# Where a recurrent layer's steps stand among an expert stage's steps: half points, earlier factors, a sigmoid on ScalarE

## The chip, the cores and the metric

The kernel runs on the eight cores of one Trainium2 chip. Each core computes 2 of 16 sequences and nothing is exchanged. The time is that of the slowest core, in device microseconds, from the first to the last instruction and what the launch adds around it.

## What is computed

Six layers on x of 16 x 256 x 128, each with a layer norm ahead of it and its result added to x: an FFN (linear, with a folded low rank part), a mixer (a recurrence, then attention on its states), the same FFN, a mixture of experts, a gated linear attention (GLA), the same mixture of experts.

```python
x = x + 0.5 * ffn(norm(x)); x = x + mixer(norm(x)); x = x + 0.5 * ffn(norm(x))
x = x + 0.5 * moe(norm(x)); x = x + gla(norm(x));   x = x + 0.5 * moe(norm(x))

def gla(x):                              # 16 heads of 8
    q, k, v = x @ Wq, x @ Wk, x @ Wv
    decay = exp(log_sigmoid(x @ Wg1 @ Wg2 + bg2) / 16)
    S[t] = decay[t][..., None] * S[t - 1] + k[t][..., None] * v[t][..., None, :]
    o[t] = einsum('hdv,hd->hv', S[t], q[t]) * 8 ** -0.5
    o = o * rsqrt(mean(o * o) + eps) * g_norm_w
    g = x @ Wg
    return (o * (g * sigmoid(g))) @ Wo

def moe(x):                              # 8 heads of 64, 8 experts; one expert a head and row
    gates = sigmoid(x @ w_gate); gm = one_hot(argmax(gates)) * gates
    values = einsum('ne,ehdk,nd->hnk', gm, value_experts, x)
    attn = softmax(causal(q @ k.T / 8))
    return einsum('ne,ehkd,hnk->nd', gm, output_experts, attn @ values)
```

## The kernel before

A core holds two sequences, 0 and 1. The first half (FFN, mixer, FFN for both) ends with sequence 0 ahead. Then come four **runs** of the expert stage: run 0 and 1 are the first mixture for sequence 0 and 1, run 2 and 3 the second. Beside run 0 stands the rest of sequence 1's first half (attention, mixer's end, FFN), beside run 1 the GLA of sequence 0, beside run 2 the GLA of sequence 1, beside run 3 nothing. In the last part of each run the front of the following run is worked in (its norm, gate logits, queries and keys: `moe_front_*`).

Each engine runs its instructions in the order in which they are written; semaphores make one engine wait for another. There is no scheduler: the order is written out by hand. Each side stage is a generator that yields the **point** at which its next step may be issued (`GLA_AT`, `END_AT`, `FFN_AT`, `FRONT_AT`, a list for each engine), and the run's own loop calls `beside.until(point)` as it goes (`Beside`). The points of a run are 0 at its start; 1 to 8 behind each of the first eight value groups (`AT_HEAD + h`); 9 to 16 behind each of the last eight (`AT_PROBS + h`); 17 behind the weighing; 18 to 33 behind each of 16 output groups (`AT_OUT + g`). For what stands beside run 0 the points are counted from 100 (`RUN`).

A run on TensorE, in `moe_tensor`: four pairs of heads, each with score rows (L1100, L1102) and two value groups of three products (`expert_values`, L1117 to L1119); then eight times a head's probabilities turned (L1143) and a value group; the factors turned (`turn_coefs`, L1133) behind the group that `COEFS_AT` names; the weighing (L1156); 16 output groups of eight products (L1170). A value group uses one of two banks and waits until VectorE has selected from the group two before it.

A run on VectorE, in `moe_vector`: `largest` (a head's row maximum, L1293), `select` (the chosen expert's values, L1281), one for each value group; the factors (1 / sum of exponentials times gate, L1309 and L1310) behind selection `COEFS_AT - 1` of the last eight; behind the weighing a product with the factors (L1318), made twice, and 16 masked products (L1326), each ahead of its output group, in a ring of three buffers. The factors go through DRAM: SP stores what ScalarE copied (L1230) and loads it back for all partitions (L1261, L1266).

GLA beside it: TensorE turns the norm, makes low rank, q and k (L1376 to L1378), z and the value rows (L1381, L427), four chunks of spread values (L452), the gate (L1396), the state sums (L495), the turn of the states (L1407), of the gated output (L1412) and the output (L1417). ScalarE copies them, and makes softplus and decay. VectorE splits the value rows (`value_low`, L444), makes for each of four chunks two outer products (L465) and two scans (L476), later the root mean square (L1505 to L1510) and the add to x (L1514). POOL adds the softplus (L630), multiplies states by queries in two halves (L485) and makes the gate's factor (L1473 to L1484); VectorE takes the reciprocal for the sigmoid (L1502). The norm's power is on POOL (L174).

## Time and profile before

| | |
|---|---|
| median of 3 runs | 295.28 us (295.25 to 295.62) |
| the profiled execution | 296.38 us |
| its span, slowest of 8 cores (290.0 to 294.6) | 294.6 us on core 1 |
| TensorE matmul busy | 262.6 us (89%), 38.5 of it products that keep the clock up (L191) |
| VectorE busy | 213.0 us (72%) |
| ScalarE busy | 124.7 us (42%) |
| POOL busy | 56.9 us (19%) |

Times in the profile are microseconds from the span's start. A row of a timeline has the start, the duration, engine, line, operation, output<-inputs, shapes, count, and in brackets the engine's idle time just before and what ended it. PE is TensorE, DVE VectorE, ACT ScalarE. The granted clock is TensorE's share of 2.4 GHz; in a single stretch it is 1 or one half.

### The profile page before, as it was taken

To read this page: it belongs to the slowest core of one execution; us is meant where nothing else is said; L and a number is where in the kernel's file an instruction comes from. 1 tells how busy PE (TensorE), PEld (TensorE's weight loads), DVE (VectorE), ACT (ScalarE), POOL (GpSimd) and SP (SyncE) were. 2 spreads that over 40 slices of the span, in tenths; PEclk is the share of its full clock that TensorE was granted. 3 is DMA by queue.
4 is the path that set the end of the run, shared out by engine and by line. 5 is a ranking of instruction groups with operands and counts; after the bars stand their busy time and mean duration, and the time that the engine had idled before them with its cause. 6 is when DMAs were issued, how large, how long until landed. Compare 5 with 4: busy or idle time off the path is not lost.

```text
span 294.6 us, 5158 instructions; the slowest of 8 cores (290.0 to 294.6 us)
## 1 busy us (share of the span) xinstructions
PE 262.6 (89%) x1933; PEld 198.7 (67%) x1933; DVE 213.0 (72%) x532; ACT 124.7 (42%) x356; POOL 56.9 (19%) x57
## 2 busy tenths in 40 slices
PE   8878799998799998789999788799987969999896
PEld 6556576447655566789767457796764759867696
DVE  2648978938396547575869987579698966797683
ACT  2154365832578971013378411215971104377000
POOL 5222005991100000120000441200035121000000
PEclk9999999999999999699999999999998999999999
DMA  7994000000009320000191200005702000066200
GB/s 170 321 334 174 0 2 0 3 0 2 0 4 200 88 75 0 2 0 2 22 238 33 72 2 2 0 0 129 164 5 72 0 0 2 23 163 140 57 2 18
DMA packets 7433, 18.57 MB, mean 63 GB/s; under 512 B 944, under 2 KB 4464, under 8 KB 7152
## 3 DMA queue, kind: packets, MB, share of 16 engines
q1 hardware_dynamic: 7408, 18.24, 23.7%
q8 instruction: 15, 0.25, 0.4%
q14 instruction: 10, 0.08, 0.1%
HBM read 17.81 MB, written 0.43 MB: 62 GB/s over the span
## 4 chain that ended last, share of the span: by engine, by line
PE 51%; DVE 27%; issue 7%; POOL 6%; ACT 5%; DMA 3%; POOLq 0%; SPq 0%; DVEq 0%; ACTq 0%
PE bank L1170 14%; DVE all_states L476 5%; PE bank L191 4%; PE bank L1117 4%; PE bank L809 3%; DVE mixer_vaug L1281 3%; PE bank L1119 3%; PE bank L1118 3%; DVE all_turned_place L1326 2%; PE bank L793 2%; DVE all_norm L183 2%; POOL all_rstd L174 2%; PE bank L1102 2%; PE bank L1100 2%; POOL all_prod L485 2%
## 5 line engine op out<-in xcount | busy, mean ns | idle before, releaser
L1281 DVE COPY_PREDICATED mixer_vaug<-moe_onehot,bank 128x512 f32<-128x512 uint32 x64 | 45.1, 728 | 15.9 <-PE bank L1119 15.7
L1170 PE MATMUL bank<-all_pack_moe_o,all_turned_place 128*128 128x128 f32 x352 | 46.8, 283 | 4.3 <-DVE all_turned_place L1326 4.0
L1170 PEld LDWEIGHTS bank<-all_pack_moe_o,all_turned_place 128*128 128x128 f32 x352 | 43.4, 197 | 6.3 <-issue 3.5
L191 PE MATMUL bank<-all_clock_rows 128*128 128x256 bf16 x275 | 38.5, 288 | 1.1 <-POOL all_clock_rows L239 1.1
L1326 DVE TENSOR_TENSOR all_turned_place<-moe_masks,mixer_probs 128x512 f32<-128x512 bf16 x44 | 30.7, 716 | 12.1 <-PE bank L1170 11.9
L1117 PE MATMUL bank<-all_experts_high,moe_n_high 128*128 128x512 f32 x64 | 30.7, 480 | 4.2 <-DVE mixer_vaug L1281 4.1
L191 PEld LDWEIGHTS bank<-all_clock_rows 128*128 128x128 bf16 x275 | 26.8, 103 | 9.6 <-issue 2.9
L1214 ACT ACTIVATE mixer_probs<-mixer_probs,moe_minus_max 128x128 f32<-128x128 f32 x64 | 28.3, 444 | 5.9 <-DVE moe_minus_max L1293 5.8
L476 DVE TENSOR_TENSOR_SCAN all_states<-all_decay,all_states 128x256 f32<-128x256 f32 x32 | 27.5, 899 | 0.0
L1223 ACT ACTIVATE all_turned_place<-bank,moe_top_gate 128x256 f32<-128x256 f32 x64 | 23.2, 418 | 10.0 <-PE bank L1143 9.8
L174 POOL TENSOR_TENSOR all_rstd<-all_var_eps,all_minus_half 128x2 f32<-128x2 f32 x12 | 8.8, 731 | 90.9 <-DVE all_var_eps L169 90.7
L1119 PE MATMUL bank<-all_experts_high,moe_n_low 128*128 128x512 f32 x64 | 25.5, 398 | 0.0
L1118 PE MATMUL bank<-all_low_moe_v,moe_n_high 128*128 128x512 f32 x64 | 25.2, 394 | 0.0
L1170 PE MATMUL bank<-all_pack_moe_o,moe_picked 128*128 128x128 f32 x160 | 22.5, 286 | 1.7 <-DVE moe_picked L1326 1.4
L1170 PEld LDWEIGHTS bank<-all_pack_moe_o,moe_picked 128*128 128x128 f32 x160 | 20.3, 199 | 2.6 <-DVE moe_picked L1326 2.6
L1117 PEld LDWEIGHTS bank<-all_experts_high,moe_n_high 128*128 128x128 f32 x64 | 12.0, 188 | 13.2 <-DVE mixer_vaug L1281 9.9
L485 POOL TENSOR_TENSOR all_prod<-all_states,all_qT 128x1024 f32<-128x1024 f32 x6 | 14.2, 2373 | 30.3 <-DVE all_states L476 30.3
L1293 DVE CUSTOM_DVE_ANT_0 mixer_probs<-bank,all_pack_moe_masks 128x128 f32<-128x128 f32 x64 | 19.0, 355 | 1.0 <-PE bank L1102 0.6
L1326 DVE TENSOR_TENSOR moe_picked<-moe_masks,mixer_probs 128x512 f32<-128x512 bf16 x20 | 15.0, 751 | 2.3 <-PE bank L1170 1.6
L1143 PE MATMUL bank<-all_pack_ffn,mixer_probs 128*128 128x128 f32 x96 | 16.2, 278 | 0.2
L1143 PEld LDWEIGHTS bank<-all_pack_ffn,mixer_probs 128*128 128x128 f32 x96 | 11.4, 140 | 5.7 <-ACT all_turned_place L1223 2.7
L1119 PEld LDWEIGHTS bank<-all_experts_high,moe_n_low 128*128 128x128 f32 x64 | 12.1, 189 | 2.8
(212 smaller groups left out, 440.4 us busy)
## 6 DMA issues: line engine op xcount, KB each, us to landing
moe_masks<-masks_out SPq DMA_DIRECT2D x32, 256.0 KB, 6.2
all_pack_moe_v<-in_moe_v SPq DMA_DIRECT2D x1, 2048.0 KB, 16.7
all_pack_moe_o<-in_moe_o SPq DMA_DIRECT2D x1, 2048.0 KB, 22.4
moe_coefs<-coefs_out SPq DMA_DIRECT2D x8, 256.0 KB, 4.1
all_pack_mix_back<-in_mix_back SPq DMA_DIRECT2D x1, 640.0 KB, 8.9
all_pack_moe_front<-in_moe_front SPq DMA_DIRECT2D x1, 608.0 KB, 11.2
all_pack_mix_front<-in_mix_front SPq DMA_DIRECT2D x1, 581.5 KB, 7.0
all_pack_gla<-in_gla SPq DMA_DIRECT2D x1, 520.5 KB, 22.9
```

Source lines behind the costliest of these rows:

```text
L191: pe.matmul(k.bank[bank][:, T:2 * T], k.clock_rows[:, 0:P], k.clock_rows[:], start=fresh, stop=True, skip_group_check=True)
L476: dve.tensor_tensor_scan(s.M[:, e, :], s.decay[:, n, :], s.kv[:, e, :], 0.0, ALU.mult, ALU.add).then_inc(s.scan_done, 1)
L485: eng.tensor_tensor(s.prod[:, e, :], s.M[:, e, :], s.qT[:, n, :].unsqueeze(1).broadcast_to([P, D // 2, T]), ALU.mult).then_inc(s.prod_read ...
L1117: pe.matmul(out, high, k.experts_high[:, e, :], start=True, stop=False)
L1118: pe.matmul(out, high, k.experts_low[:, e, :], start=False, stop=False)
L1119: pe.matmul(out, low, k.experts_high[:, e, :], start=False, stop=True).then_inc(s.experts_ready, 1)
L1143: ins = pe.transpose(s_banks[h % 2][:, b * P:(b + 1) * P], s.probs[:, h, b * P:(b + 1) * P], w["ident"])
L1170: ins = pe.matmul(acc[:, t * C:(t + 1) * C], s.picked[g % 3][:, j, t * P:(t + 1) * P], w["moe_o"][:, p, e + j, :], start=(g == 0 and j == ...
L1214: ins = act.activation(s.probs[:, h, at], s.probs[:, h, at], ACT.Exp, scale=-1.0, bias=s.minus_max[:, h, t:t + 1], accum_out=s.sums[:, t * ...
L1223: ins = act.activation(s.probsT[:, h, at], s_banks[h % 2][:, at], ACT.Copy, scale=s.top_gate[:, t * EH + h:t * EH + h + 1])
L1281: dve.copy_predicated(s.values[:, t, :, :], s.onehot[:, t, :, e:e + 1].bitcast(U32).broadcast_to([P, EH, EK]), e_banks[j % 2][:, :].rearra ...
L1326: dve.tensor_tensor(s.picked[g % 3], s.masks[:, p, e:e + 2, :], s.oT[:, p, :].unsqueeze(1).broadcast_to([P, 2, T]), ALU.mult).then_inc(s.p ...
```

## The change

It moves steps between points, adds points, and changes four pieces of work:

- Run 0: mixer's end and FFN of sequence 1 get earlier points on all engines (`END_AT`, `FFN_AT`): the end from 115-118 to 114-116, in front of the weighing (117); the FFN one or two points earlier.
- Runs 1 and 2: nearly all points of `GLA_AT` are earlier. New half points (0.5, 2.5, 4.5, 6.5) stand on TensorE and VectorE ahead of a pair's first value group or selection.
- The front of the following run (`FRONT_AT`) comes one output group later in part.
- `COEFS_AT`: in runs 1 and 2 the factors are made one selection earlier.
- GLA without a bias on v: a chunk's two outer products become one of 512 elements.
- GLA's q and k are copied ahead of z and the value rows, with a semaphore of their own.
- The sigmoid is exp(-log(1 + exp(-g))) on ScalarE (two more activations) in place of an addition on POOL and a reciprocal on VectorE. The gate's copies move from point 12 to 17 on ScalarE.

```diff
--- before.py
+++ after.py
@@ -60,8 +60,8 @@
 END = 1000
 
 
-GLA_AT = {"tensor": (3, 5, 6, 7, 8, 9, 11, 12, 14, 17, 18, 22, 23), "scalar": (3, 3, 5, 6, 6, 7, 12, 20, 20, 27, 30),
-          "pool": (2, 8, 13, 13, 14, 14, 14), "vector": (0, 1, 6, 8, 10, 12, 13, 16, 20, 22, 24)}
+GLA_AT = {"tensor": (2.5, 4, 4.5, 6.5, 7, 8, 10, 11, 13, 16, 17, 22, 23), "scalar": (2, 3, 4, 4, 4, 5, 17, 17, 20, 20, 27),
+          "pool": (0, 4, 12, 12, 17, 17, 21), "vector": (0, 0.5, 4.5, 7, 8, 10, 12, 20, 22, 25)}
 
 
 FRONT_STEPS = 15
@@ -74,9 +74,9 @@
 A_FRONT_AT = {"tensor": (41, 42, 43, 44), "scalar": (41, 42, 43, 44), "vector": (40, 41, 44, 44, 44)}
 B_ATTENTION_AT = {"tensor": (44, 44, 101, 101, 103, 103, 105, 105, 107, 107, 109, 109, 110, 110, 111, 111, 112, 112, 113, 113),
                   "scalar": (44, 44, 101, 102, 103, 104, 105, 106, 107, 108, 109, 109, 110, 110, 111, 111, 113)}
-END_AT = {"tensor": (115, 116, 117), "scalar": (116,), "vector": (115, 118)}
-FFN_AT = {"tensor": (120, 121), "scalar": (120,), "pool": (118, 119), "vector": (118, 119, 124)}
-FRONT_AT = {"tensor": (25, 26, 26, 27), "scalar": (31, 32, 32, 32), "pool": (20, 20), "vector": (25, 25, 30, 32, 33)}
+END_AT = {"tensor": (114, 115, 116), "scalar": (115,), "vector": (114, 116)}
+FFN_AT = {"tensor": (119, 120), "scalar": (119,), "pool": (116, 118), "vector": (116, 118, 123)}
+FRONT_AT = {"tensor": (26, 27, 27, 28), "scalar": (31, 32, 32, 32), "pool": (25, 25), "vector": (25, 26, 31, 32, 33)}
 
 LOG_EXP_SET = "natural_log_exp_and_others"
 
@@ -459,13 +459,13 @@
     if chunk == 0:
         dve.wait_ge(s.qkT_ready, n + 1)
     dve.wait_ge(s.v_ready, of(n, chunk + 1, D // 2))
-    for e in (2 * chunk, 2 * chunk + 1):
-        v = v_bank[:, (e % 2) * T:(e % 2 + 1) * T]
-        if v_bias is None:
-            ins = dve.tensor_tensor(s.kv[:, e, :], v, s.kT[:, n, :], ALU.mult)
-        else:
-            ins = dve.scalar_tensor_tensor(s.kv[:, e, :], v, v_bias[:, e:e + 1], s.kT[:, n, :], ALU.add, ALU.mult)
-        ins.then_inc(s.kv_done, 1)
+    if v_bias is None:
+        dve.tensor_tensor(s.kv[:, 2 * chunk:2 * chunk + 2, :], v_bank[:, :].rearrange("p (e t) -> p e t", t=T),
+                          s.kT[:, n, :].unsqueeze(1).broadcast_to([P, 2, T]), ALU.mult).then_inc(s.kv_done, 2)
+    else:
+        for e in (2 * chunk, 2 * chunk + 1):
+            dve.scalar_tensor_tensor(s.kv[:, e, :], v_bank[:, (e % 2) * T:(e % 2 + 1) * T], v_bias[:, e:e + 1],
+                                     s.kT[:, n, :], ALU.add, ALU.mult).then_inc(s.kv_done, 1)
     if chunk == 0:
         dve.wait_ge(s.decay_ready, n + 1)
 
@@ -918,7 +918,7 @@
 Q_BANKS, K_BANKS, LOGIT_BANKS = E_BANKS, ((4, 2), (6, 5)), (1, 7)
 ORDER = [(t, e) for e in range(NE) for t in range(TILES)]
 
-COEFS_AT = (2, 2, 2, 1)
+COEFS_AT = (2, 1, 1, 1)
 
 
 def moe_stage(nc, k):
@@ -1180,6 +1180,7 @@
             if r == 0:
                 expert_values(0)
             turn_masks()
+        beside.until(AT_HEAD + 2 * p - 0.5)
         for h in (2 * p, 2 * p + 1):
             if r or h:
                 expert_values(h)
@@ -1299,6 +1300,7 @@
     for p in range(PAIRS):
         largest(2 * p)
         largest(2 * p + 1)
+        beside.until(AT_HEAD + 2 * p - 0.5)
         for h in (2 * p, 2 * p + 1):
             select(h)
             beside.until(AT_HEAD + h)
...
@@ -1375,7 +1377,7 @@
     pe.wait_ge(s.nT_ready, n + 1)
     pe.matmul(u[0:GLA_RANK, 0:T], w["gla_g1"], s.nT[:, n, :], start=True, stop=True).then_inc(s.low_psum, 1)
     pe.matmul(v[:, 0:T], w["gla_q"], s.nT[:, n, :], start=True, stop=True)
-    pe.matmul(v[:, T:2 * T], w["gla_k"], s.nT[:, n, :], start=True, stop=True)
+    pe.matmul(v[:, T:2 * T], w["gla_k"], s.nT[:, n, :], start=True, stop=True).then_inc(s.qk_psum, 1)
     yield at[2]
     pe.wait_ge(s.low_ready, n + 1)
     pe.matmul(x[:, 0:T], w["gla_g2"], s.low[:], start=True, stop=True).then_inc(s.qkz_ready, 1)
@@ -1431,21 +1433,24 @@
     act.activation(s.low[:], u[0:GLA_RANK, 0:T], ACT.Copy).then_inc(s.low_ready, 1)
     yield at[2]
 
+    act.wait_ge(s.qk_psum, n + 1)
+    act.activation(s.kT[:, n, :], v[:, T:2 * T], ACT.Copy)
+    act.activation(s.qT[:, n, :], v[:, 0:T], ACT.Copy).then_inc(s.qkT_ready, 1)
+    yield at[3]
     act.wait_ge(s.qkz_ready, n + 1)
     act.activation(s.z_relu[:, n, :], x[:, 0:T], ACT.Relu, bias=s.minus_bg[:], scale=-1.0)
     act.activation(s.z_exp[:, n, :], x[:, 0:T], ACT.Abs, bias=k.w["gla_bg"]).then_inc(s.z_read, 1)
     value_high(act, s, u, n)
-    yield at[3]
-    act.activation(s.kT[:, n, :], v[:, T:2 * T], ACT.Copy)
-    act.activation(s.qT[:, n, :], v[:, 0:T], ACT.Copy).then_inc(s.qkT_ready, 1)
     yield at[4]
     softplus_log(act, chain, s, n)
     yield at[5]
     decay_scalar(act, s, n, -1.0 / GLA_NORM)
     yield at[6]
     act.wait_ge(s.gate_psum, n + 1)
-    act.activation(s.gate[:], x[:, 0:TILES * C], ACT.Copy)
-    act.activation(s.gate_exp[:], x[:, 0:TILES * C], ACT.Exp, scale=-1.0).then_inc(s.gate_exp_ready, 1)
+    chain.link(act.activation(s.gate_exp[:], x[:, 0:TILES * C], ACT.Exp, scale=-1.0))
+    act.activation(s.gate[:], x[:, 0:TILES * C], ACT.Copy).then_inc(s.gate_exp_ready, 1)
+    chain.link(act.activation(s.gate_exp[:], s.gate_exp[:], ACT.Ln, bias=1.0))
+    act.activation(s.gate_exp[:], s.gate_exp[:], ACT.Exp, scale=-1.0).then_inc(s.sigmoid_ready, 1)
     yield at[7]
     act.wait_ge(s.sum_ready, n + 1)
     act.activation(s.oT[:], v[:, 0:T], ACT.Copy, scale=D ** -0.5).then_inc(s.oT_ready, 1)
@@ -1470,8 +1475,6 @@
     query_states(pool, s, n, 1)
     yield at[4]
     pool.wait_ge(s.gate_exp_ready, n + 1)
-    pool.tensor_scalar(s.gate_exp[:], s.gate_exp[:], 1.0, None, ALU.add).then_inc(s.one_added, 1)
-
     pool.tensor_tensor(s.gate[:].rearrange("p (t c) -> p t c", c=C), s.gate[:].rearrange("p (t c) -> p t c", c=C),
                        k.w["gnorm"].unsqueeze(1).broadcast_to([P, TILES, C]), ALU.mult).then_inc(s.gate_ready, 1)
     yield at[5]
@@ -1497,19 +1500,15 @@
         yield at[3 + chunk]
         outer_and_scan(dve, s, k.bank[GLA_V_BANKS[chunk]], None, n, chunk)
     yield at[7]
-
-    dve.wait_ge(s.one_added, n + 1)
-    dve.reciprocal(s.gate_exp[:], s.gate_exp[:]).then_inc(s.sigmoid_ready, 1)
-    yield at[8]
     dve.wait_ge(s.o_sq_ready, n + 1)
     chain.link(dve.tensor_reduce(s.ms[:].rearrange("p (t h) -> p t h", h=H),
                                  s.o_sq[:].rearrange("p (t e h) -> p t h e", e=D, h=H), AX_X, ALU.add))
     dve.tensor_scalar(s.ms[:], s.ms[:], 1.0 / D, RMS_EPS, ALU.mult, ALU.add).then_inc(s.z_ready, 1)
-    yield at[9]
+    yield at[8]
     refine_root(dve, chain, s, s.ms, n)
     dve.tensor_tensor(s.on[:].rearrange("p t (e h) -> p t e h", h=H), u[:, 0:TILES * C].rearrange("p (t e h) -> p t e h", e=D, h=H),
                       s.rs[:].rearrange("p (t h) -> p t h", h=H).unsqueeze(2).broadcast_to([P, TILES, D, H]), ALU.mult).then_inc(s.on_ready, 1)
-    yield at[10]
+    yield at[9]
     dve.wait_ge(s.out_ready, n + 1)
     dve.tensor_tensor(flat(seq(k, n)), flat(seq(k, n)), u[:, 0:TILES * C], ALU.add).then_inc(s.x_done, 1)
 
```

## Rows read from the trace of the kernel before

**Rows 1.** spans and granted clock of each core

```profile
core 1: 294.6 us, clock 0.983
...
core 7: 290.5 us, clock 1.000
```

**Rows 2.** the four runs on core 1: busy us (instructions), granted clock, DMA

```profile
82.70:141.70 59.00, 54.88 (x409) 41.02 (x409) 37.68 (x101) 28.03 (x79) 3.54 (x4) 0.94 0.20 46
141.70:197.60 55.90, 49.64 (x349) 37.97 (x347) 45.49 (x115) 22.93 (x75) 11.24 (x10) 1.00 0.20 49
197.60:254.00 56.40, 51.15 (x350) 38.74 (x349) 45.87 (x115) 22.73 (x74) 11.22 (x10) 0.97 0.21 49
254.00:294.60 40.60, 36.32 (x268) 29.60 (x267) 28.87 (x70) 13.85 (x50) 0.00 (x0) 1.00 0.30 73
```

**Rows 3.** TensorE's timeline, core 1, run 0's out stage: start, us, instruction, [idle]

```profile
117.98 1.16 PE L1170 MATMUL bank<-all_pack_moe_o,all_turned_place 128*128 128x128 f32 x8 [1.22 <-DVE all_turned_place L1326]
...
120.52 2.07 PE L1170 MATMUL bank<-all_pack_moe_o,moe_picked 128*128 128x128 f32 x8 [1.38 <-DVE moe_picked L1326]
```

**Rows 4.** TensorE's timeline on core 7: start of run 0, out stage, start of run 1

```profile
82.32 0.49 PE L1100 MATMUL bank<-moe_kT,moe_qT 64*128 64x128 f32 x4 [0.18 <-ACT moe_kT L1016]
...
126.94 0.41 PE L198 MATMUL bank<-all_pack_ffn,all_norm 128*128 128x128 f32 x2 [0.50 <-DVE all_norm L183]
...
136.65 1.06 PE L1170 MATMUL bank<-all_pack_moe_o,moe_picked 128*128 128x128 f32 x8
137.54 1.06 PE L1170 MATMUL bank<-all_pack_moe_o,all_turned_place 128*128 128x128 f32 x8
138.53 0.49 PE L1100 MATMUL bank<-moe_kT,moe_qT 64*128 64x128 f32 x4
```

**Rows 5.** TensorE's timeline on core 3: first scores of run 0

```profile
83.40 0.49 PE L1100 MATMUL bank<-moe_kT,moe_qT 64*128 64x128 f32 x4 [0.18 <-ACT moe_kT L1016]
```

**Rows 6.** TensorE's timeline on core 1, run 1

```profile
151.85 1.13 PE L427 MATMUL bank<-all_nT,all_pack_gla 128*128 128x256 f32 x4
...
168.80 0.50 PE L1117 MATMUL bank<-all_experts_high,moe_n_high 128*128 128x512 f32 x1 [1.14 <-DVE mixer_vaug L1281]
...
169.69 0.65 PE L1156 MATMUL bank<-all_turned_place,mixer_vaug 128*64 128x256 f32 x4
...
174.69 1.13 PE L1170 MATMUL bank<-all_pack_moe_o,all_turned_place 128*128 128x128 f32 x8 [1.15 <-DVE all_turned_place L1326]
...
180.74 0.44 PE L1412 MATMUL bank<-all_pack_ffn,mixer_oT 128*128 128x128 f32 x2 [0.74 <-POOL mixer_oT L1484]
...
186.05 0.41 PE L198 MATMUL bank<-all_pack_ffn,all_norm 128*128 128x128 f32 x2 [1.26 <-DVE all_norm L183]
```

**Rows 7.** VectorE's timeline on core 1, run 1

```profile
153.65 0.69 DVE L444 TENSOR_TENSOR all_v_parts<-bank,all_v_parts 64x512 fp32r<-64x512 f32 x1 [1.59 <-ACT all_v_parts L437]
...
156.74 0.74 DVE L465 TENSOR_TENSOR all_states<-bank,all_kT 128x256 f32<-128x256 f32 x2
157.39 1.27 DVE L476 TENSOR_TENSOR_SCAN all_states<-all_decay,all_states 128x256 f32<-128x256 f32 x2
...
163.89 1.80 DVE L476 TENSOR_TENSOR_SCAN all_states<-all_decay,all_states 128x256 f32<-128x256 f32 x2
...
168.05 1.33 DVE L1281 COPY_PREDICATED mixer_vaug<-moe_onehot,bank 128x512 f32<-128x512 uint32 x2
...
171.43 1.75 DVE L1502 RECIPROCAL mixer_qk<-mixer_qk 128x256 f32<-128x256 f32 x1 [0.90 <-POOL mixer_qk L1473]
173.10 0.63 DVE L1318 TENSOR_TENSOR mixer_probs<-bank,moe_coefs 128x512 f32<-128x512 f32 x1
```

**Rows 8.** ScalarE's timeline on core 1, a logarithm of 128x256 in run 1

```profile
155.37 0.42 ACT L625 ACTIVATE all_z_exp<-all_z_exp 128x256 f32<-128x256 f32 x1
```

**Rows 9.** POOL's timeline on core 1, the first state product of run 1

```profile
162.17 2.40 POOL L485 TENSOR_TENSOR all_prod<-all_states,all_qT 128x1024 f32<-128x1024 f32 x1 [5.58 <-DVE all_states L476]
```

**Rows 10.** DMA issues of the page; last number: median us to landing

```profile
moe_coefs<-coefs_out SPq DMA_DIRECT2D x8, 256.0 KB, 4.1
```

More of the change, by code:

```diff
@@ L1354, in gla_stage @@
     s.minus_bg = s.sb("minus_bg", [P, 1])
-    (s.low_psum, s.low_ready, s.gate_psum, s.gate_exp_ready, s.gate_ready, s.one_added, s.sigmoid_ready, s.o_sq_ready,
+    (s.low_psum, s.low_ready, s.gate_psum, s.gate_exp_ready, s.gate_ready, s.sigmoid_ready, s.o_sq_ready,
      s.z_ready, s.guess_ready, s.on_ready, s.gated_ready, s.on_turned, s.onT_ready, s.out_ready, s.x_done, s.oT_ready,
-     s.o_rows, s.bg_ready) = s.sems(
-        "low_psum", "low_ready", "gate_psum", "gate_exp_ready", "gate_ready", "one_added", "sigmoid_ready", "o_sq_ready",
+     s.o_rows, s.bg_ready, s.qk_psum) = s.sems(
+        "low_psum", "low_ready", "gate_psum", "gate_exp_ready", "gate_ready", "sigmoid_ready", "o_sq_ready",
         "z_ready", "guess_ready", "on_ready", "gated_ready", "on_turned", "onT_ready", "out_ready", "x_done", "oT_ready",
-        "o_rows", "bg_ready")
+        "o_rows", "bg_ready", "qk_psum")
     return s
```

## Prediction

> **What bounds the kernel now.** First I read spans and clocks by core [rows 1]: the time is that of the slowest core, and core 1 is 4.1 us behind core 7, which alone was never cut from 2.4 to 1.2 GHz (granted clock 1.000 against 0.983). So part of the time is TensorE's half clock, and where that falls differs by core. Then the stage view [rows 2]: runs 0, 1 and 2 of the expert stage take 59.0, 55.9 and 56.4 us, run 3, which has nothing beside it, 40.6. The change touches runs 0 to 2 alone. TensorE is busy for 49.6 of run 1's 55.9 us and VectorE for 45.5: neither is full, and both run in program order, so the loss is in places where one stands in front of the other. TensorE's timeline shows these places. In run 0 [rows 3] it waits 1.22 and 1.38 us behind the weighing, since VectorE has the mixer's end and the FFN's norm in front of the masked products; core 1's clock falls to half in there. In run 1 [rows 6] it waits 1.14 us for a selection behind the last scan, 1.15 us for the first masked product, 0.74 us for the gated output and 1.26 us for the norm of the run that follows. VectorE's timeline [rows 7] tells why the 1.15 is there: a reciprocal of 1.75 us that waited 0.90 us for POOL's "add one" stands in front of the factors' product at 173.10.
>
> The profiled execution took 296.38 us, 1.78 us more than its span of 294.6. The median of the runs shown is 295.28, 1.1 less. I make the sum against 296.38 and take half of that 1.1 off at its end, since it is about one fall of the clock more or less on the slowest core.
>
> **Run 0.** What moves is the same work. The mixer's eight transposes, two transposes and output matmuls stand ahead of the weighing instead of round it, so the weighing starts 0.6 us later and the first expert output about 0.4 us later than now. Behind it VectorE no longer has the add to x and the statistics in front of the second masked product. Laid out with the durations of now (a factors' or a masked product 0.66, between 0.63 at 173.10 and 0.69 at 153.65 in [rows 7]; norm statistics 1.0, an estimate; one output group 0.89, as from 136.65 to 137.54 in [rows 4]), outputs 0 to 2 follow one another with 0.5, 0.3 and 0.2 us of waiting instead of 1.22 and 1.38. FRONT_AT puts the next norm's turn behind output 8 instead of 7, so that an output covers POOL's power, and the turn starts some 9.5 us behind output 0. On core 7 that is 125.1 with seven outputs left instead of 126.94 with eight [rows 4]: 1.84 + 0.89 = **2.7 us** gained, run 0 taking 53.5 us. Core 1 gains the half clock's 2.8 us as well: 59.0 [rows 2] against 138.53 - 82.32 = 56.2 on core 7 [rows 4].
>
> **Runs 1 and 2, up to the weighing.** Times are those of run 1 on core 1. The value rows are issued ahead of the fifth and sixth value groups, each 0.89 long (168.80 to 169.69), so 1.8 earlier: 151.85 becomes about 150.05, and value_low, 1.8 us behind the rows [rows 6, 7], starts at 151.8 instead of 153.65. From there VectorE has no idle time up to the last scan, before and after. The last scan ended at 168.05; now it ends 1.85 earlier for the early start, 1.3 later because selections 4 and 5 come behind value_low, 0.65 earlier because selection 12 comes behind the scan, and 0.5 earlier because the third pair of scans no longer sits out POOL's product of 2.40 us (1.80 against 1.27, [rows 7, 9]): 166.35. The last value group was released by selection 13; now selection 12 (167.0) releases the one before it and the last starts near 168.1 instead of 168.80. Then come the second state sum, for which POOL's product is ready at 166.35 + 2.4 = 168.75, and the weighing. From the last value group's end the two took 169.69 to 174.69 - 1.15 = 173.54 [rows 6], 0.24 of it a wait for the last selection that the sum now covers: 168.1 + 0.89 + 3.85 - 0.24 = 172.6. Gain **0.95 us**.
>
> The edit has a new wait in there. COEFS_AT puts the factors behind the first late selection, but two pairs of scans now stand in front of that: factors at 166.35 - 2 x 1.92 - 3 x 0.65 = 160.55 (outer products 0.65, scans 1.27, selections 0.65). TensorE gets there at 158.5, having waited 0.9 us for selection 7, and stands for 2.1 us; behind the waiting transpose are a value chunk, a probability turn and the next value group, and that group would wait for selection 8 till 160.3 anyway. So the wait itself costs about 0.3 us, inside the sum above. The factors' DMAs on SP leave 0.5 us later than now; two rounds of at most 4.1 us [rows 10] land by 169.5, and are needed at 171.2.
>
> Such a stretch, 3 us of waiting in 3.8, is worse than that of run 0 [rows 3], after which the clock fell. I take it that it falls to 1.2 GHz in nearly all cores in both runs. Its price: a mean clock of 0.97 in run 2 [rows 2] is 2 x 0.03 x 56.4 = 3.4 us at half clock; in run 0 it was 0.94, 7.1 us, and core 1 was 2.8 us longer there than core 7, 0.4 us for each. That makes 1.4 us a fall, and nothing for what lies in the wait itself. I take 1.2, twice, between 0 and 1.7 (half of 3.4).
>
> **The pairs.** One product of 512 elements takes the place of two of 256. The two took 0.65 us up to the scan (156.74 to 157.39), and an instruction on bank and SBUF of 512 elements took 0.63 (at 173.10) and 0.69 (at 153.65) [rows 7]. I take nothing, between -0.02 and +0.04 each, eight times.
>
> The Trainium skill (VectorE: DVE Perf Modes, "The TRN2 errata") says that an instruction from PSUM pays a fixed 120 cycles beside one for each element, which a merged pair pays once. An estimate from that page is 0.125 us for each pair, and the sum would be 1.0 us lower. The pair's 0.65 us in the trace, already that of one instruction, speaks against it.
>
> **Sigmoid.** The logarithm and exponential added on ScalarE cost 0.42 us each [rows 8], with the gate's two copies 1.6 us, right behind the last probability copy, and ScalarE is idle while TensorE weighs. POOL's addition and VectorE's 1.75 go. Without that cover (a late last probability copy) the state copy behind the gate would be up to 1.6 us late.
>
> **Out stage of runs 1 and 2.** The first masked product is ready when the weighing ends, and the turn of the states comes ahead of output 0. The gated output's turn, now 180.74 - 173.54 = 7.2 behind the weighing and sum, comes at 6.5: VectorE's reduction still follows the third masked product, and the wait there grows from 0.74 to about 1.0. Gain **0.7**. From there to the next norm's turn it was 5.3 us (180.74 to 186.05) with three outputs in between; now the add to x, the statistics and POOL's power lie under four outputs, 4.7 us. Gain 0.6 + 0.89 = **1.5**. That is 3.15: run 1 goes from 55.9 to 52.7, and run 2, which has the same order and lost 0.5 more to POOL's product and the clock, from 56.4 to the same 52.7.
>
> **Sum.** Core 1: 294.6 - 5.5 - 3.2 - 3.7 = 282.2, and 2.4 for the clock: 284.6. But the slowest core is then one that lost time ahead of run 0, which no edit touches: core 3 starts run 0 at 83.40 [rows 5]. 83.4 + 53.5 + 2 x 53.9 + 40.6 (run 3 and the store [rows 2]) = 285.3, and 1.78 round the span 287.1; less half of 1.1 for the median: **286.5 us**.
>
> **Rivals.**
> 1. The clock stays up in the waits for the factors (the shorter waits of run 1 left core 1 at full clock; those of run 2 did not): 286.5 - 2.4 = 284.1. Chance 0.25.
> 2. The head gives nothing: value_low is ahead of selections 4 and 5, and if ScalarE's chain (copies of k and q, two of z, the rows) delivers 1.5 to 2 us later than I laid out, VectorE stands, and the weighing is late by as much in both runs: about 290.5. For it: ScalarE now does the copies of q and k in front of those. Against: it has idle time there. Chance 0.18.
> 3. No change: the reordered stages leave TensorE with more short waits, and the clock falls four more times in each of runs 1 and 2 on the slowest core, at 1.2 us each, 286.5 + 9.6 = 296.1. For it: falls are what sets the slowest core now. Against: the out stage's waits get fewer. Chance 0.03.
> 4. Slower: TensorE, in order, waits for value_low's selections; each us that value_low is late passes one to one to the weighing, as VectorE has no idle time behind it. From 4.6 us in each of the two runs on (value_low at 156.4 instead of 151.8) the gain is gone; at 6 us it would be 298.5. It takes a cycle of waits between the three engines that I do not see. Chance 0.05.
>
> My forecast has 0.49: 285 to 289. The range for 8 in 10 goes from rival 1, less up to 1.1 for the median, to rival 2: **283.0 to 291.0**. 0.2% is 0.6 us, about what a measurement of this kernel can tell. Faster 0.92 (the forecast, rivals 1 and 2), within it 0.03, slower 0.05.
>
> **What would show it.** Run 0: no wait over 0.6 us behind the weighing, and its length 53.5. Runs 1 and 2: no reciprocal of the gate; a wait of some 2 us at the transpose of the factors and half clock behind it; the weighing done 30.9 us into the run; first output without a wait; gated turn at 37.4, the next norm's turn at 42; runs of 52.7 or, with half clock, 53.9. It is wrong if value_low starts later than 10.5 us into the run, if the scans grow, or if the wait for the factors is short.

## The result: 0.9% faster, a third of the forecast

The changed kernel takes 293.46 us (median of 15 runs; the kernel before 296.17 beside it), a ratio of 0.9908 with a 95% interval of 0.9886 to 0.9929. The forecast was 286.5, range 283.0 to 291.0: right in its sign, outside its range, and wrong in size by a factor of three. The profiled execution took 294.27, 1.77 more than its span of 292.5. Four executions further down (two of e1, one each of e4 and e5), in which the cores of one die ran at a granted clock of 0.81 to 0.90 and the time was 309 to 313 us, are left out of all figures.

Spans and granted clocks of the changed kernel, where [rows 1] stands for before:

```profile
core 1: 292.5 us, clock 0.971
...
core 7: 290.2 us, clock 0.976
```

The slowest core gained 2.1 us, and no core keeps its clock any more; core 7 had 1.000. The stage view of core 1, its four runs, against [rows 2] (length; TensorE, weight load, VectorE, ScalarE, POOL busy; then granted clock, DMA share, GB/s):

```profile
83.36:136.67 53.31, 51.90 (x410) 38.25 (x410) 37.20 (x101) 27.98 (x79) 3.93 (x4) 1.00 0.23 51
136.67:193.32 56.65, 50.09 (x349) 39.61 (x348) 45.09 (x110) 23.76 (x77) 10.76 (x9) 0.97 0.20 48
193.32:250.77 57.45, 50.79 (x348) 40.21 (x347) 45.14 (x110) 23.55 (x76) 10.76 (x9) 0.94 0.20 48
250.77:292.50 41.73, 36.33 (x268) 29.62 (x267) 28.90 (x70) 13.84 (x50) 0.00 (x0) 1.00 0.30 71
```

Run 0 fell from 59.0 to 53.31, as forecast (53.5). Runs 1 and 2 should have fallen from 55.9 and 56.4 to 53.9 and rose to 56.65 and 57.45. Run 3, which no edit touches, is 1.1 longer. 83.36 + 53.31 + 56.65 + 57.45 + 41.73 = 292.5, where the forecast's terms gave 285.3: of the 7.2 us, 6.3 are runs 1 and 2, 1.1 is run 3, and run 0 gives back 0.2.

Where run 1 lost it is to be seen on VectorE and POOL together. VectorE's timeline of run 1 on core 1, which starts at 136.67 (start, us, instruction, idle before):

```profile
147.07 0.69 DVE L444 TENSOR_TENSOR all_v_parts<-bank,all_v_parts 64x512 fp32r<-64x512 f32 x1 [1.12 <-ACT all_v_parts L437]
...
155.25 0.71 DVE L1282 COPY_PREDICATED mixer_vaug<-moe_onehot,bank 128x512 f32<-128x512 uint32 x1
155.85 0.24 DVE L1311 RECIPROCAL moe_coef<-moe_sums 128x16 f32<-128x16 f32 x1
156.12 1.67 DVE L1312 TENSOR_TENSOR moe_coef<-moe_coef,moe_top_gate 128x16 f32<-128x16 f32 x1
...
158.34 0.67 DVE L463 TENSOR_TENSOR all_states<-bank,all_kT 128x512 f32<-128x512 f32 x1
159.04 1.27 DVE L476 TENSOR_TENSOR_SCAN all_states<-all_decay,all_states 128x256 f32<-128x256 f32 x2
160.35 0.73 DVE L1282 COPY_PREDICATED mixer_vaug<-moe_onehot,bank 128x512 f32<-128x512 uint32 x1
162.51 0.73 DVE L1282 COPY_PREDICATED mixer_vaug<-moe_onehot,bank 128x512 f32<-128x512 uint32 x1 [1.43 <-PE bank L1119]
```

POOL's timeline there:

```profile
155.41 2.34 POOL L485 TENSOR_TENSOR all_prod<-all_states,all_qT 128x1024 f32<-128x1024 f32 x1 [6.82 <-DVE all_states L476]
```

TensorE's timeline there:

```profile
153.51 0.50 PE L1117 MATMUL bank<-all_experts_high,moe_n_high 128*128 128x512 f32 x1 [1.20 <-DVE mixer_vaug L1282]
...
157.84 0.28 PE L1133 MATMUL bank<-all_pack_ffn,moe_coef 128*16 128x128 f32 x1 [3.37 <-DVE moe_coef L1312]
...
158.68 0.78 PE L1117 MATMUL bank<-all_experts_high,moe_n_high 128*128 128x512 f32 x1
...
171.03 0.44 PE L1409 MATMUL bank<-all_pack_ffn,mixer_qk_sq 128*128 128x128 f32 x2
...
177.43 0.44 PE L1414 MATMUL bank<-all_pack_ffn,mixer_oT 128*128 128x128 f32 x2 [0.74 <-POOL mixer_oT L1487]
...
182.61 0.41 PE L198 MATMUL bank<-all_pack_ffn,all_norm 128*128 128x128 f32 x2
```

The factors' product has 16 elements in each partition. It takes 0.18 us in run 3 and in the kernel before, and 1.67 here. It is over at 157.79; POOL's state product, started at 155.41, is over at 157.75. So it looks as if it waited for POOL (e2 tries this), and the transpose on TensorE waited 3.37 us for it, not 2.1. The kernel before at this place, VectorE and TensorE, run 1 on core 1:

```profile
160.07 0.18 DVE L1310 TENSOR_TENSOR moe_coef<-moe_coef,moe_top_gate 128x16 f32<-128x16 f32 x1
```

```profile
160.30 0.28 PE L1133 MATMUL bank<-all_pack_ffn,moe_coef 128*16 128x128 f32 x1
```

Behind the wait the clock is at half (a 128x512 matmul takes 0.78 instead of 0.50). The stage view of that stretch:

```profile
158.20:161.60 3.40, 3.40 (x16) 3.11 (x15) 2.81 (x5) 0.95 (x3) 0.00 (x0) 0.50 0.01 2
```

TensorE is busy all through it and VectorE then stands 1.43 us for a value group (162.51). In the kernel before, this stretch of run 1 had neither the wait of 3.37 nor that of 1.43. All eight cores have half clock at this place in both runs.

### The profile page after: what moved, and what is told of

It is laid out like the page before. It is cut to its first block, busy times and chain, and to the rows that moved or that the text cites. A ratio compares the mean times of both kernels' runs of the same rounds, so it can differ in the third digit from the quotient of the medians.

```text
span 292.5 us, 5156 instructions; the slowest of 8 cores (289.5 to 292.5 us)
## 1 busy us (share of the span) xinstructions
PE 261.7 (89%) x1933; PEld 201.1 (69%) x1933; DVE 211.4 (72%) x522; ACT 126.3 (43%) x360; POOL 56.4 (19%) x55
## 4 chain that ended last, share of the span: by engine, by line
PE 54%; DVE 27%; issue 7%; ACT 5%; DMA 3%; POOL 3%; POOLq 0%; SPq 0%; DVEq 0%; ACTq 0%
PE bank L1170 14%; PE bank L1117 4%; DVE all_states L476 4%; PE bank L191 4%; PE bank L1119 3%; PE bank L1118 3%; PE bank L809 3%; DVE mixer_vaug L1282 3%; PE bank L1143 2%; PE bank L793 2%; DVE all_norm L183 2%; DVE all_turned_place L1328 2%; PE bank L973 2%; DMA moe_coefs<-coefs_out 2%; DVE mixer_probs L1320 1%
## 5 line engine op out<-in xcount | busy, mean ns | idle before, releaser
L1170 PE MATMUL bank<-all_pack_moe_o,all_turned_place 128*128 128x128 f32 x352 | 44.7, 278 | 3.2 <-DVE all_turned_place L1328 2.8
L1170 PEld LDWEIGHTS bank<-all_pack_moe_o,all_turned_place 128*128 128x128 f32 x352 | 41.5, 192 | 5.3 <-issue 3.5
L1328 DVE TENSOR_TENSOR all_turned_place<-moe_masks,mixer_probs 128x512 f32<-128x512 bf16 x44 | 31.5, 739 | 8.7 <-PE bank L1170 8.3
L1117 PE MATMUL bank<-all_experts_high,moe_n_high 128*128 128x512 f32 x64 | 30.9, 483 | 3.0 <-DVE mixer_vaug L1282 2.9
L476 DVE TENSOR_TENSOR_SCAN all_states<-all_decay,all_states 128x256 f32<-128x256 f32 x32 | 26.1, 855 | 0.5
L174 POOL TENSOR_TENSOR all_rstd<-all_var_eps,all_minus_half 128x2 f32<-128x2 f32 x12 | 9.5, 790 | 85.2 <-DVE all_var_eps L169 85.1
L1170 PE MATMUL bank<-all_pack_moe_o,moe_picked 128*128 128x128 f32 x160 | 21.7, 278 | 0.7 <-DVE moe_picked L1328 0.7
L1170 PEld LDWEIGHTS bank<-all_pack_moe_o,moe_picked 128*128 128x128 f32 x160 | 19.5, 192 | 1.2 <-DVE moe_picked L1328 1.2
L1143 PE MATMUL bank<-all_pack_ffn,mixer_probs 128*128 128x128 f32 x96 | 17.5, 294 | 0.0
L1143 PEld LDWEIGHTS bank<-all_pack_ffn,mixer_probs 128*128 128x128 f32 x96 | 12.6, 151 | 5.1 <-ACT all_turned_place L1224 2.1
L1328 DVE TENSOR_TENSOR moe_picked<-moe_masks,mixer_probs 128x512 f32<-128x512 bf16 x20 | 13.8, 689 | 2.5 <-PE bank L1170 2.3
## 6 DMA issues: line engine op xcount, KB each, us to landing
all_pack_moe_v<-in_moe_v SPq DMA_DIRECT2D x1, 2048.0 KB, 17.4
```

What stands on the lines that cost most here:

```text
L476: dve.tensor_tensor_scan(s.M[:, e, :], s.decay[:, n, :], s.kv[:, e, :], 0.0, ALU.mult, ALU.add).then_inc(s.scan_done, 1)
L1117: pe.matmul(out, high, k.experts_high[:, e, :], start=True, stop=False)
L1143: ins = pe.transpose(s_banks[h % 2][:, b * P:(b + 1) * P], s.probs[:, h, b * P:(b + 1) * P], w["ident"])
L1170: ins = pe.matmul(acc[:, t * C:(t + 1) * C], s.picked[g % 3][:, j, t * P:(t + 1) * P], w["moe_o"][:, p, e + j, :], start=(g == 0 and j == ...
L1328: dve.tensor_tensor(s.picked[g % 3], s.masks[:, p, e:e + 2, :], s.oT[:, p, :].unsqueeze(1).broadcast_to([P, 2, T]), ALU.mult).then_inc(s.p ...
```

## Experiments

Ratios are to the kernel before, run beside. Theory 1: the loss is the collision of the factors' product with POOL's. Theory 2: it is the half clock that follows any long wait. The first four runs start from the changed kernel, e5 from the kernel before, e7 to e10 from e1, e11 from e7. Lengths of runs 1 and 2 (core 1; a core with no fall where one is named) carry the verdicts, as they repeat from core to core to 0.06 us while the clock stays up.

**e1: factors sooner.** The function `factors` holds their three lines (wait, reciprocal, product); it is called behind the eighth selection, ahead of the second pair of scans.

```
             select(h)
+            if h == EH - 1 and r in (1, 2):
+                factors()
             beside.until(AT_HEAD + h)
...
-        if h == COEFS_AT[r] - 1:
+        if h == COEFS_AT[r] - 1 and r not in (1, 2):
```

> The changed kernel with one edit: in runs 1 and 2 VectorE makes the factors (reciprocal and product) behind the eighth selection, ahead of the second pair of scans, instead of behind the ninth, so POOL's state product has not started. Theory 1 (in the changed kernel the factors' product of 128x16 takes 1.67 us instead of 0.18 because both its inputs lie in SBUF and POOL's state product is reading SBUF): here the product takes under 0.25 us; TensorE no longer waits at the factors' transpose (3.37 us in the changed kernel on core 1), but some 1.5 us for a selection in front of the next value group; the first scan of the third pair now sits out POOL's product by about 0.6 us; the last scan ends about 2.5 us sooner in the run; runs 1 and 2 each 2 to 3 us shorter, time about 288.5 us where the changed kernel has 293.5. Theory 2 (what was lost is the half clock behind a stretch of waiting, wherever the wait stands): the wait moves in front of the next value group, the clock falls as before and the gain is under 1 us per run, 292 or more.

Ratio 0.9728 (0.9674 to 0.9781), 288.0 and 288.1 us. VectorE and the stage view, core 1:

```profile
152.83 0.18 DVE L1301 TENSOR_TENSOR moe_coef<-moe_coef,moe_top_gate 128x16 f32<-128x16 f32 x1
...
156.76 1.74 DVE L476 TENSOR_TENSOR_SCAN all_states<-all_decay,all_states 128x256 f32<-128x256 f32 x2
...
160.33 1.28 DVE L476 TENSOR_TENSOR_SCAN all_states<-all_decay,all_states 128x256 f32<-128x256 f32 x2
```

```profile
135.90:189.80 53.90, 48.81 (x349) 38.27 (x348) 43.80 (x110) 23.75 (x77) 10.79 (x9) 1.00 0.21 50
189.80:243.83 54.03, 48.81 (x349) 38.27 (x348) 43.83 (x110) 23.54 (x76) 10.81 (x9) 1.00 0.21 51
```

The product is at 0.18 again, nothing waits for it, no core has a fall in runs 1 and 2, and both are some 3 us shorter. POOL's product (155.00, 2.37 us) now meets the third pair of scans: 1.74 against 1.28 for the fourth.

**e2: POOL waits** for the factors before its first state product.

```
     yield at[2]
+    pool.wait_ge(k.moe.coef_ready, n + 2)
     query_states(pool, s, n, 0)
```

> The changed kernel with one edit: POOL waits for the factors before its first state product in runs 1 and 2. Theory 1 (collision of two readers of SBUF): the factors' product takes under 0.25 us, TensorE's wait at the factors' transpose falls from 3.37 to about 1.9 us, and POOL's product starts some 0.8 us later and collides with the third pair of scans instead, whose two scans take about 2.0 us instead of 1.27; of the 1.5 us about 0.5 is left as a gain in each run, time about 292.5. If the 1.67 us are the product's own in this place (a wait on the reciprocal, or the small shape), they stay and nothing changes: 293.5.

290.55 us, ratio 0.9818 (0.9767 to 0.9869). VectorE and POOL, run 2 on core 1:

```profile
212.17 0.17 DVE L1312 TENSOR_TENSOR moe_coef<-moe_coef,moe_top_gate 128x16 f32<-128x16 f32 x1
...
213.66 2.26 DVE L476 TENSOR_TENSOR_SCAN all_states<-all_decay,all_states 128x256 f32<-128x256 f32 x2
```

```profile
212.42 2.38 POOL L485 TENSOR_TENSOR all_prod<-all_states,all_qT 128x1024 f32<-128x1024 f32 x1 [7.79 <-DVE moe_coef L1312]
```

The same product in the same place takes 0.17 as soon as POOL is not at work, and the scans take over a part of its stall. So the 1.67 was POOL's, not the instruction's: the collision of theory 1 is shown. TensorE's wait fell to 1.87; half clock followed it in nine of sixteen cases (two runs, eight cores), where it followed the wait of 3.4 in all sixteen. Run 2 takes 54.54 us where the clock stays up; run 1 of core 1, with a fall, 56.00.

**e3: the wait filled.** TensorE runs matmuls that nothing reads inside the wait.

```
         if h == COEFS_AT[r]:
+            if r in (1, 2):
+                keep_clock(pe, k, S_BANKS[2], 24, True)
             turn_coefs()
```

> The changed kernel with one edit: ahead of the factors' transpose in runs 1 and 2 TensorE runs 24 matmuls of 128x256 on the rows of the clock's warm-up, into a part of a bank that nothing reads, some 2.6 us inside the wait of 3.4. Theory 2 (the half clock behind the wait is what costs): the granted clock stays at 1.00 in runs 1 and 2, the value groups behind the factors take 0.50 instead of 0.78 and the two runs each get shorter by the price of the fall, 1.2 us by the prediction: about 291. Theory 1 (the collision alone costs and the half clock lies under VectorE's work): the clock stays up and the time moves by under 0.6 us. If the clock falls all the same, the run tells nothing of its price.

289.45 us, ratio 0.9777 (0.9738 to 0.9816). Stage view, runs 1 and 2 of core 1:

```profile
136.68:191.70 55.02, 51.17 (x373) 40.45 (x372) 44.92 (x110) 23.75 (x77) 10.77 (x9) 1.00 0.20 49
191.70:246.81 55.11, 51.24 (x373) 40.43 (x372) 44.92 (x110) 23.53 (x76) 10.75 (x9) 1.00 0.21 50
```

VectorE, run 1 on core 1:

```profile
156.11 1.67 DVE L1314 TENSOR_TENSOR moe_coef<-moe_coef,moe_top_gate 128x16 f32<-128x16 f32 x1
...
159.04 1.27 DVE L476 TENSOR_TENSOR_SCAN all_states<-all_decay,all_states 128x256 f32<-128x256 f32 x2
```

The product still takes 1.67, and the clock stays up on all cores in both runs. With the same instructions otherwise, the changed kernel takes 56.53 to 57.53 in run 1 and 56.49 to 57.60 in run 2: the half clock costs **1.4 to 2.5 us a run**. Theory 2 is right too, and is the larger part: with the collision and the clock up a run is 1.1 us longer than in e1. It was not one or the other: the collision lengthened the wait from 1.87 to 3.4 us, and behind the longer wait the clock fell every time.

**e4: factors where they were before.**

```
-COEFS_AT = (2, 1, 1, 1)
+COEFS_AT = (2, 2, 2, 1)
```

> The changed kernel with the factors where the kernel before has them, one selection later (behind the tenth) in runs 1 and 2, and TensorE's transpose behind the next value group. Theory 1: the product is asked for at about 156.7 on the changed kernel's times and ends with POOL's product at about 157.8, so it takes about 1.1 us instead of 1.67 and the scans behind it start 0.5 us sooner; TensorE runs a value group inside the wait, which splits into two of 0.7 to 1.5 us; gain 0.5 to 1.5 us per run, about 291.5 us. Prediction's reading (placing the factors sooner costs next to nothing): no difference, 293.5. If the sooner factors pay for their DMA (the first masked product waits for it), it is slower than 293.5.

Ratio 0.9793 (0.9739 to 0.9848). VectorE, run 1 on core 4:

```profile
155.74 1.08 DVE L1312 TENSOR_TENSOR moe_coef<-moe_coef,moe_top_gate 128x16 f32<-128x16 f32 x1
...
157.45 1.27 DVE L476 TENSOR_TENSOR_SCAN all_states<-all_decay,all_states 128x256 f32<-128x256 f32 x2
```

The product takes 1.08 us, as expected, and TensorE waits 0.97 and 0.90 in two places with a value group between them. Runs 1 and 2 take 54.3 to 54.5 without a fall and 54.4 to 55.3 with one. Core by core that is 1.2 to 3.2 us less than in the changed kernel: so much the edit of COEFS_AT alone costs in each of the two runs, beside the other edits.

**e5: run 0's part alone**, on the kernel before.

```
-END_AT = {"tensor": (115, 116, 117), "scalar": (116,), "vector": (115, 118)}
-FFN_AT = {"tensor": (120, 121), "scalar": (120,), "pool": (118, 119), "vector": (118, 119, 124)}
+END_AT = {"tensor": (114, 115, 116), "scalar": (115,), "vector": (114, 116)}
+FFN_AT = {"tensor": (119, 120), "scalar": (119,), "pool": (116, 118), "vector": (116, 118, 123)}
```

> The kernel before with one part of the change alone: run 0's second sequence ends ahead of the weighing (the points of the mixer's end and the FFN). The prediction's step: run 0 takes 53.5 us on every core (56.2 to 59.0 before), without a wait over 0.6 us behind the weighing and without a fall of the clock, and runs 1 to 3 stay as they are (55.9, 55.9 to 56.4, 40 to 41); on the slowest core 83.4 + 53.5 + 55.9 + 56.2 + 40.6 + 1.8, about 291.5 us. Rival: only the clock's fall of the slowest cores is won back and run 0 stays at 56: about 294. If this part alone is as fast as the whole change (293.5) or faster, the change of runs 1 to 3 took time.

292.45 us, ratio 0.9842 (0.9784 to 0.9899). Run 0 takes 53.8 us on all cores at full clock, runs 1 and 2 stay at 55.9 and 56.3. The ratio is lower than that of the whole change, though the two intervals overlap a little (0.9899 and 0.9886); the lengths decide: runs 1 and 2 of core 1 sum to 112.2 us here and to 114.1 in the changed kernel, and run 0 gets only 0.5 shorter there. The rest of the change took time on balance.

**e8: the next run's front one output sooner** on TensorE and VectorE, as before the change; POOL's points stay.

```
-FRONT_AT = {"tensor": (26, 27, 27, 28), ..., "pool": (25, 25), "vector": (25, 26, 31, 32, 33)}
+FRONT_AT = {"tensor": (25, 26, 26, 27), ..., "pool": (25, 25), "vector": (25, 25, 30, 32, 33)}
```

> The run with the early factors (e1), with the next run's norm and front one output sooner on TensorE and VectorE, as in the kernel before. The prediction gave 1.5 us for four outputs in place of three between the gated output's turn and the next norm's turn: here TensorE should wait over 1 us again for the norm, and runs 1 and 2 be 0.9 to 1.5 us longer each (55 instead of 53.9), with a fall of the clock more where the wait is long: about 290. If the wait is hidden anyway, no difference: 288. Run 0 has its norm early enough in both: 53.3 to 53.5.

289.41 us, ratio 0.9749 (0.9683 to 0.9815). TensorE waits 1.25 us for the norm again, but runs 0, 1 and 2 are only 0.5 us longer each (53.84, 54.43, 54.54): less than the expected 0.9.

**e10: the sigmoid on VectorE and POOL again.** The gate's copies stay at point 17.

```
-    chain.link(act.activation(s.gate_exp[:], s.gate_exp[:], ACT.Ln, bias=1.0))
-    act.activation(s.gate_exp[:], s.gate_exp[:], ACT.Exp, scale=-1.0).then_inc(s.sigmoid_ready, 1)
...
+    pool.tensor_scalar(s.gate_exp[:], s.gate_exp[:], 1.0, None, ALU.add).then_inc(s.one_added, 1)
...
+    yield 17
+    dve.wait_ge(s.one_added, n + 1)
+    dve.reciprocal(s.gate_exp[:], s.gate_exp[:]).then_inc(s.sigmoid_ready, 1)
```

> The run with the early factors (e1), with the sigmoid where the kernel before has it: one exponential on ScalarE, POOL adds one, VectorE takes the reciprocal of 128x256 in front of the factors' first product. The prediction: 1.75 us of VectorE ahead of that product come back, which were 1.15 us of waiting for the first masked product in the kernel before; the turn of the states behind the weighing covers 0.45. Here TensorE should wait 0.7 to 1.2 us for the first masked product, runs 1 and 2 take 54.6 to 55.1 instead of 53.9, time about 290. If POOL's addition is late too, it is more. If the wait is hidden (the product waits for the end of the weighing anyway), no difference, 288.

290.00 us, ratio 0.9787 (0.9749 to 0.9825). VectorE and TensorE, run 1 on core 1:

```profile
164.88 1.75 DVE L1508 RECIPROCAL mixer_qk<-mixer_qk 128x256 f32<-128x256 f32 x1 [0.82 <-POOL mixer_qk L1481]
166.55 0.63 DVE L1325 TENSOR_TENSOR mixer_probs<-bank,moe_coefs 128x512 f32<-128x512 f32 x1
```

```profile
168.13 2.02 PE L1170 MATMUL bank<-all_pack_moe_o,all_turned_place 128*128 128x128 f32 x16 [1.16 <-DVE all_turned_place L1333]
```

Runs 1 and 2 take 55.08 and 55.49: moving the sigmoid is worth 1.2 and 1.5 us, the largest gain in these runs among the parts that were tried alone. The earlier points of GLA_AT were not. Run 1 is 2.0 us shorter in e1 than in the kernel before (55.9 to 53.9); 1.2 of it is the sigmoid's and 0.5 FRONT_AT's, the pairs of e7 took 0.24 back, and some 0.5 is left, an estimate, for the earlier points and the early factors.

**e7: single outer products.**

```
-        dve.tensor_tensor(s.kv[:, 2 * chunk:2 * chunk + 2, :], ...).then_inc(s.kv_done, 2)
+        for e in (2 * chunk, 2 * chunk + 1):
+            dve.tensor_tensor(s.kv[:, e, :], ...).then_inc(s.kv_done, 1)
```

> The run with the early factors (e1), with the outer products one by one again (two of 256 elements for one of 512, eight times). Prediction: no difference (each pair -0.02 to +0.04 us). From the changed kernel's trace, where a pair takes 0.70 us up to the scan and not 0.65: runs 1 and 2 about 0.2 us shorter each. By the fixed 120 cycles of an instruction that the Trainium skill gives (VectorE: DVE Perf Modes, The TRN2 errata), an estimate: 0.5 us longer each.

286.08 us, ratio 0.9639 (0.9587 to 0.9690), the lowest of all. VectorE in e7 and in e1, core 1, first two pairs; the step from product to scan is what a pair costs:

```profile
149.40 0.73 DVE L464 TENSOR_TENSOR all_states<-bank,all_kT 128x256 f32<-128x256 f32 x2
150.06 1.26 DVE L476 TENSOR_TENSOR_SCAN all_states<-all_decay,all_states 128x256 f32<-128x256 f32 x2
152.19 0.75 DVE L464 TENSOR_TENSOR all_states<-bank,all_kT 128x256 f32<-128x256 f32 x2
```

```profile
150.00 0.68 DVE L463 TENSOR_TENSOR all_states<-bank,all_kT 128x512 f32<-128x512 f32 x1
150.78 1.27 DVE L476 TENSOR_TENSOR_SCAN all_states<-all_decay,all_states 128x256 f32<-128x256 f32 x2
152.93 0.68 DVE L463 TENSOR_TENSOR all_states<-bank,all_kT 128x512 f32<-128x512 f32 x1
```

Two singles take 0.66 up to the scan, a pair 0.78 the first time and 0.70 or 0.71 after. Runs 1 and 2 are 0.24 and 0.31 shorter with singles (53.66 and 53.72). By the Trainium skill's 120 cycles for each instruction from PSUM (VectorE: DVE Perf Modes, "The TRN2 errata") they would have been 0.5 longer, an estimate. This trace does not agree: two singles in a row, at 0.66, do not pay it twice.

**e9 and e11: run 3.** In e9 run 3's factors are made as early as in e1, and turned one value group sooner (`COEFS_AT = (2, 1, 1, 0)`). In e11 ScalarE issues run 3's factor stores (`act.dma_start(s.coefs_out...)`), so that they stand in another queue than the broadcast of the masks.

> The run with the early factors (e1), and the factors of run 3 as early: VectorE makes them behind the eighth selection, TensorE turns them one value group sooner. Runs 0 to 2 as there (53.3, 53.9, 54.0). If what holds up run 3's first output (0.4 to 2.2 us by core) is the factors' way over DRAM behind the masks' broadcast, it starts some 1.2 us sooner and run 3 takes 39.8 to 40.4 on the cores that had 41: about 287 us where e1 had 288.1. If the store waits for the end of the broadcast whenever it is issued, nothing changes: 288.

> The run with early factors and single products (e7), and in run 3 ScalarE issues the factors' two stores to DRAM itself, so that they stand in another queue than the masks' broadcast; the loads stay on SyncE. Runs 0 to 2 as there (53.3, 53.7, 53.7). If the store's 2.5 to 4 us in run 3 are the place behind the broadcast in one queue, it lands some 1 to 1.5 us sooner, the first output waits 0.4 to 0.9 us instead of 0.4 to 1.8, and run 3 takes 39.8 to 40.5 on every core: about 285.3 where e7 had 286.1. If it is the sixteen engines or the memory that are shared, whatever the queue, nothing changes: 286.

Ratios 0.9699 (0.9640 to 0.9757) and 0.9677 (0.9634 to 0.9720), beside 0.9728 of e1 and 0.9639 of e7: nothing that can be told from them. SyncE's DMA issues in run 3 on core 1, e1 (run 3 from 243.83), then e9 (from 244.61):

```profile
256.88 0.73 SPq L1262 DMA_DIRECT2D coefs_out<-moe_coefsT  x2
260.31 1.26 SPq L1267 DMA_DIRECT2D moe_coefs<-coefs_out  x2
```

```profile
256.73 0.73 SPq L1262 DMA_DIRECT2D coefs_out<-moe_coefsT  x2
261.23 1.26 SPq L1267 DMA_DIRECT2D moe_coefs<-coefs_out  x2
```

The load, which waits for the stores to land, goes out 16.5 and 16.6 us into run 3 though the stores left at 13.1 and 12.1. By core it goes out at 15.7 to 16.9 in e1 and 15.8 to 16.7 in e9, about when the masks' broadcast has landed (15.8 to 17.0 in both); in e7 at 15.6 to 16.8, in e11 at 15.8 to 17.4. So neither an earlier store nor another queue lets the load out sooner. That the broadcast is what holds the stores up is not shown, as no run moved or shortened it. The first output of run 3 waits 0.4 to 2.4 us by core for the factors, in all these kernels, and on some cores the clock falls about there (43.0 us for run 3 on core 5 of e4).

## Why the prediction was wrong

**Right:** run 0. Its wait behind the weighing is 0.38, the next norm's turn comes 9.3 us behind output 0 (forecast 9.5) and the length is 53.3. e5 and e8 split its gain: 2.4 of core 7's 56.2 from the mixer's end and FFN, 0.5 from FRONT_AT; forecast 2.7 for both. Right too: value_low at 10.40 us into run 1 (10.05), the gated turn 6.4 behind the weighing and sum (6.5; 177.43 - 171.03), no wait for the first masked product, the sigmoid hidden on ScalarE (its last exponential ends at 169.30, the weighing at 171.03), half clock in nearly all cores in both runs (it was all eight). The sign came out right by run 0 alone: it gained 5.7 us on core 1, while runs 1 and 2, from which 4.5 us were forecast, took 1.8 more.

**The step that failed: "The edit has a new wait in there".** It priced the wait for the factors at 2.1 us, of which 0.3 counted, left their product as short as it was, and took 1.2 for a fall. The weighing was done 34.4 us into run 1 (171.03 - 136.67) instead of 30.9. The change puts the product one selection behind the second pair of scans. That pair is what releases POOL's state product, so the two overlap. The rows held a warning: I used [rows 7] and [rows 9] to say that the third pair "no longer sits out" POOL's product, and booked 0.5 us for it. What I did not ask was which VectorE instruction stands beside that product afterwards. Something must: it lasts 2.4 us, and the selections and outer products, which read a bank and lose nothing beside POOL (0.71 in the changed kernel, 0.68 in e1), fill less than that up to the next pair of scans.

What this costs is read from run 1 on cores that keep their clock. VectorE's loss is what the product takes over 0.18 and the third pair of scans over 1.27:

| | product | third pair | VectorE's loss | TensorE's wait for the factors | run 1 | run 1 less the loss |
|---|---|---|---|---|---|---|
| e1, core 1 | 0.18 | 1.74 | 0.47 | 0 | 53.90 | 53.43 |
| e4, core 4 | 1.08 | 1.27 | 0.90 | 0.90 | 54.34 | 53.44 |
| e2, core 3 | 0.18 | 2.34 | 1.07 | 1.87 | 54.50 | 53.43 |
| e3, core 1 | 1.67 | 1.27 | 1.49 | 0.74, behind the fill | 55.02 | 53.53 |

The line of e2 that no fence above shows:

```profile
156.82 2.34 DVE L476 TENSOR_TENSOR_SCAN all_states<-all_decay,all_states 128x256 f32<-128x256 f32 x2
```

The run follows VectorE's loss one to one, to 0.1 us, and TensorE's wait for the factors adds nothing of its own while the clock stays up. So the account is:
- VectorE's stand for POOL: 1.5 us in each run, forecast nothing;
- the wait for the factors by itself: nothing, forecast 0.3;
- the half clock behind it: 1.4 to 2.5 us (e3), forecast 1.2 with a bound of 1.7.

The price of a fall was taken from run 0 and run 2 of before. In run 2 core 1's fall had cost nothing (56.34; the cores without one take 56.32 to 56.35). What sets run 2 apart from run 1 there, which the prediction laid to POOL's product and the clock, is POOL's product alone: the third pair takes 2.20 instead of 1.80. In the changed kernel a fall costs 1.4 to 1.6 us where the run's mean clock is 0.97, and 1.9 to 2.5 where it is 0.94. Here VectorE stood for a value group behind it (162.51).

**Terms mis-sized.** Even with the factors moved out of the way and the clock up (e1, 53.9), run 1 is 1.5 above the forecast's 52.4 (52.7 less the 0.3 for that wait). Pairs: +0.24 in run 1 and +0.31 in run 2 (e7), forecast zero, bounds -0.08 and +0.16 for a run's four. In e1 the third pair of scans still sits out POOL's product: +0.5 (0.47 in the table), forecast gone. FRONT_AT and what goes with it: gated turn to the norm's turn takes 5.18 (182.61 - 177.43) with four outputs, forecast 4.7: +0.5. value_low: +0.35. Together 1.6.

**Run 3** was taken at 40.6 from core 1; it is 39.8 to 43.2 by core and kernel. On the slowest core that was +1.1. It lies in the first output's wait for the factors (2.23 us on core 1, 1.15 before); why it was longer on core 1 this time stays open (its eight cores start run 3 within 1.9 us of each other, before within 4.4, but that was not tried).

**Rivals.** None of the four was the case. The third came nearest with its clock falls, of which core 1 had two and not eight, and its price for one (1.2) was too low; the second had the head late, but through value_low, which was on time. Its 290.5 and the third's 296.1 bracket the result without describing it.

The Trainium skill states the rule that I should have weighed (SBUF — State Buffer, "Who interferes with whom"): a VectorE instruction with two inputs in SBUF and a GpSimd instruction that reads SBUF use the same read interface, which only one of them can hold at a time, and whichever is issued second has to wait. This case's traces agree in the rows shown: the product 1.67 instead of 0.18, a scan pair 1.74 to 2.34 instead of 1.27, while the reciprocal (0.24), with one input, and the selections and outer products, with an input from a bank, are as fast as without POOL.

## What to carry to other kernels

When an instruction is moved on VectorE, list what POOL runs at its new place, and ask for each VectorE instruction there whether both its inputs lie in SBUF; a stall that an edit "removes" from one instruction falls on the next such one. A handoff that TensorE waits for should not stand close behind the instruction that releases POOL: one selection sooner (e1), ahead of it, made each run some 3 us shorter. And a wait of several us is priced with the half clock behind it, by whether the other engines wait for TensorE in that stretch: a fall cost nothing in run 2 of before and up to 2.5 us here.

## What the runs showed of the hardware that was not expected

- A product of 128x16 took 1.67 us beside POOL's product of 128x1024, 0.17 in the same place with POOL idle (e2).
- One VectorE product of 128x512 from a bank costs 0.70 to 0.78 up to the scan behind it, two of 128x256 0.66 (e1, e7).
- The load behind a store of 4 KB to DRAM went out within 1.1 us of the end of a broadcast of 2 MB that was under way, whether the store left 1 us sooner (e9) or by another engine's queue (e11).
